# Three of nine weight splits of the second feed-forward layer moved from ScalarE and VectorE to GpSimd

## The diff under test

Jobs 6 to 8 of fc2 (its rows 1536 to 2303, used in steps 12 to 17 of fc2) leave the shared list. GpSimd does them alone, one after the other, when the attention's outputs have been transposed: each is loaded on GpSimd's own queue into two of the three slots of `att`, scaled in place, rounded to the high half, and subtracted to the low half. The deviations of the second quarter's layer norm come after the first load's issue and before its split; those of the third and fourth quarters come after the last split. TensorE waits for these jobs on GpSimd's semaphore.

```diff
-ADA_JOBS, WP_JOBS, W1_JOBS, W2_JOBS = 10, 3, 4, 9
+ADA_JOBS, WP_JOBS, W1_JOBS, W2_JOBS = 10, 3, 4, 6
...
-LATE_JOBS = {0: 19, 3: 20, 7: 21, 9: 22, 11: 23, 13: 24, 15: 25}
+LATE_JOBS = {0: 19, 3: 20, 7: 21, 9: 22}
...
-        own_jobs = w1_jobs[W1_JOBS:]
+        own_jobs, last_jobs = w1_jobs[W1_JOBS:], w2_jobs[W2_JOBS:]
...
+            def split(j, raw, h, l):
+
                 pool.tensor_scalar(raw, raw, WSCALE, None, ALU.mult).then_inc(own_scaled, 1)
                 pool.wait_ge(own_scaled, j + 1)
                 pool.tensor_copy(h, raw).then_inc(own_high, 1)
                 pool.wait_ge(own_high, j + 1)
                 pool.tensor_tensor(l, raw, h, ALU.subtract).then_inc(own_done, 1)
...
-            for c in range(1, NQ):
+            raw = att[:, 1:3, :]
+            for n, (loads, _, (h, l, _)) in enumerate(last_jobs):
+
+                if n == 0:
+                    pool.wait_ge(att_mm, NQ * KC)
+                else:
+                    pool.wait_ge(own_done, len(own_jobs) + n)
+                pool.dma_start(raw, loads[0][1]).then_inc(last_in, 16)
+                if n == 0:
+                    deviations(NQ + 1)
+                pool.wait_ge(last_in, 16 * (n + 1))
+                split(len(own_jobs) + n, raw, h, l)
+            for c in range(2, NQ):
                 deviations(NQ + c)
...
-                            pe.wait_ge(job_done, W2_FIRST - ADA_JOBS + m // 2 + 1)
+                            if m // 2 < W2_JOBS:
+                                pe.wait_ge(job_done, W2_FIRST - ADA_JOBS + m // 2 + 1)
+                            else:
+                                pe.wait_ge(own_done, len(own_jobs) + m // 2 - W2_JOBS + 1)
```

More of the change, by code:

```diff
@@ L268, in block_kernel @@
         own_in = [sem("own_in0"), sem("own_in1")]
+        last_in = sem("last_in")
         own_scaled, own_high, own_done = (sem(n) for n in ("own_scaled", "own_high", "own_done"))
@@ L659, in load @@
                     pool.dma_start(own_room(j, rows, src), src).then_inc(own_in[j % 2], 16)
+            def split(j, raw, h, l):
+                pool.tensor_scalar(raw, raw, WSCALE, None, ALU.mult).then_inc(own_scaled, 1)
+                pool.wait_ge(own_scaled, j + 1)
+                pool.tensor_copy(h, raw).then_inc(own_high, 1)
+                pool.wait_ge(own_high, j + 1)
+                pool.tensor_tensor(l, raw, h, ALU.subtract).then_inc(own_done, 1)
             load(0)
@@ L667, in _ @@
                 pool.wait_ge(own_in[j % 2], 16 * (j // 2 + 1))
[L668 to L672, removed]
+                split(j, raw, h, l)
                 if j + 2 < len(own_jobs):
```

## The computation

```python
ada = silu(c) @ ada_w + ada_b          # six vectors of D
shift_msa, scale_msa, gate_msa, shift_mlp, scale_mlp, gate_mlp = split(ada, 6)
qkv = modulate(layernorm(x), shift_msa, scale_msa) @ qkv_w + qkv_b
# attention in each token, between its 16 heads as grouped in the reference
x = x + gate_msa * (attention(qkv) @ proj_w + proj_b)
h = gelu(modulate(layernorm(x), shift_mlp, scale_mlp) @ fc1_w + fc1_b)
x = x + gate_mlp * (h @ fc2_w + fc2_b)
```

```python
q, k, v = qkv[:, :, 0], qkv[:, :, 1], qkv[:, :, 2]
attn = softmax(einsum('nthd,ntkd->nthk', q * scale, k))
out = einsum('nthk,ntkd->nthd', attn, v).transpose(0, 2, 1, 3).reshape(n, t, d)
```

## The kernel as it stood

| | before |
|---|---|
| time, median of 3 runs | 471.61 us (470.22 to 472.31) |
| the profiled execution's own time | 474.73 us |
| its span on the slowest core | 473.2 us |
| spans of the eight cores | 461.4 to 473.2 us |
| TensorE busy | 418.4 us (88%) |
| VectorE busy | 267.1 us (56%) |
| ScalarE busy | 187.6 us (40%) |
| GpSimd busy | 106.8 us (23%) |

### One profiled run, no edit

One profiled execution on the slowest core, in us unless ns is written; L12 is line 12 of the kernel. 1 busy time (PEld: TensorE's weight loads), 2 busy tenths in 40 slices (PEclk: granted clock), 3 DMA queues, 4 the chain that ended last, 5 costly groups with the idle time before them and its releaser, 6 DMA issues.

```text
span 473.2 us, 11355 instructions; the slowest of 8 cores (461.4 to 473.2 us)
## 1 busy us (share of the span) xinstructions
PE 418.4 (88%) x3848; PEld 355.9 (75%) x3848; DVE 267.1 (56%) x592; ACT 187.6 (40%) x458; POOL 106.8 (23%) x109
## 2 busy tenths in 40 slices
PE   0389999579798887989899999999999999999995
PEld 0368778469597676878787788888888888888884
DVE  0778857387547958799738565644235432342224
ACT  2146457578447465777542333122111221121110
POOL 4614443044026989402131000000000000000000
PEclk9999999869898889999999999999999999999998
DMA  7997779832845597621001222000001000010001
GB/s 189 318 273 140 105 135 262 228 98 64 176 100 141 133 296 199 155 75 53 1 1 52 60 93 75 21 31 1 2 1 51 1 1 2 1 51 1 0 2 51
DMA packets 30962, 43.10 MB, mean 91 GB/s; under 512 B 3783, under 2 KB 20437, under 8 KB 30778
## 3 DMA queue, kind: packets, MB, share of 16 engines
q1 hardware_dynamic: 24987, 23.61, 20.5%
q0 software_dynamic: 2880, 9.74, 8.0%
q10 hardware_dynamic: 3039, 9.02, 6.6%
HBM read 30.28 MB, written 2.36 MB: 69 GB/s over the span
## 4 chain that ended last, share of the span: by engine, by line
PE 71%; DVE 8%; DMA 7%; issue 6%; ACT 4%; POOL 1%; SPq 1%; DVEq 0%; ACTq 0%; POOLq 0%
PE ps L1151 22%; PE ps L1312 21%; PE ps L1185 13%; PE ps L1277 5%; DMA big<-qkv_out 4%; PE ps L1095 2%; DMA stage_gates<-biases 2%; PE ps L1238 2%; DMA tok<-L_cond_fc_w 2%; DVE qkv_out L924 1%; PE ps L1222 1%; ACT probs_h L779 1%; DVE w_l L860 1%; DVE stats L815 1%; PE ps L1229 1%
## 5 line engine op out<-in xcount | busy, mean ns | idle before, releaser
L1312 PE MATMUL ps<-big 128*128 128x288 f16 x864 | 116.3, 286 | 0.5 <-DVE big L1033 0.5
L804 ACT ACTIVATE big<-ps,f_bias 128x256 f32<-128x256 f32 x72 | 34.1, 474 | 171.9 <-PE ps L1151 168.8
L1312 PEld LDWEIGHTS ps<-big 128*128 128x128 f16 x864 | 84.4, 98 | 20.2 <-issue 0.7
L1185 PE MATMUL ps<-xh,big 128*128 128x256 f16 (+1 forms) x504 | 78.1, 291 | 15.7 <-DVE qkv_out L924 14.4
L1031 DVE CAST big<-big 128x256 f16<-128x256 f32 x72 | 21.0, 292 | 99.8 <-ACT big L804 99.8
L1185 PEld LDWEIGHTS ps<-xh,big 128*128 128x128 f16 (+1 forms) x504 | 51.1, 105 | 26.6 <-issue 18.3
L1151 PE MATMUL ps<-xh,w_h 128*128 128x256 f16 x360 | 62.8, 273 | 0.2 <-issue 0.2
L1151 PE MATMUL ps<-xh,w_l 128*128 128x256 f16 x360 | 58.9, 273 | 0.0
L1151 PE MATMUL ps<-xl,w_h 128*128 128x256 f16 x288 | 43.2, 273 | 0.0
L1151 PEld LDWEIGHTS ps<-xh,w_h 128*128 128x128 f16 x360 | 35.2, 98 | 6.1 <-issue 0.3
L924 DVE SCALAR_TENSOR_TENSOR qkv_out<-ps,qkv_out 128x256 f16<-128x256 f32 (+1 forms) x60 | 24.8, 417 | 24.7 <-ACT qkv_out L751 24.5
(11 more groups left out here) (137 smaller groups left out, 668.8 us busy)
## 6 DMA issues: line engine op xcount, KB each, us to landing
big<-qkv_out SPq DMA_DIRECT2D x116, 64.0 KB
stage_gates<-L_cond_fc_w SPq DMA_DIRECT2D x9, 576.0 KB, 3.9
big<-L_cond_qkv_w ACTq DMA_DIRECT2D x7, 640.0 KB, 17.3
tok<-L_cond_fc_w POOLq DMA_DIRECT2D x6, 576.0 KB, 6.1
w_l<-L_cond_ada_w ACTq DMA_DIRECT2D x4, 576.0 KB, 12.7
w_l<-L_cond_ada_w POOLq DMA_DIRECT2D x4, 576.0 KB, 10.5
out<-tok SPq DMA_DIRECT2D x3, 576.0 KB, 2.8
tok<-x_blocks ACTq DMA_DIRECT2D x1, 1152.0 KB, 28.5
```

Source lines behind the costliest of these rows:

```text
L804: act.activation(gelu[:, m % 3, :], ps[:, fc1_bank(m), 0:QT], ACT.Gelu, bias=f_bias[:, m:m + 1], scale=1 / WSCALE).then_inc(gelu_done, 1)
L1185: last = pe.matmul(ps[0:m, bank, 0:QT], wa[:, 0:m], xa[:, quarter(a)], start=(i == 0), stop=(i == PASSES - 1))
L1312: last = pe.matmul(ps[:, 2 * u + k, 0:HALF], ga[:, m % 3, u * P:(u + 1) * P], wa[:, m, k * HALF:(k + 1) * HALF], start=(m == 0 and i == 0) ...
```

## Measured

Run time went up by 2.0%.

| | before | after |
|---|---|---|
| time, median of the runs compared | 470.92 us (467.08 to 472.88, 6 runs) | 479.31 us (477.65 to 483.13, 6 runs) |
| ratio, 95% interval | | 1.0196 [1.0156, 1.0235] |
| the profiled execution | 474.73 us, span 473.2 us | 479.74 us, span 478.2 us |
| first quarter of the feed-forward part | 52.1 or 52.2 us on each core | 59.7 to 64.0 us, mean 61.9 |
| the other three quarters | 166.2 us | 166.2 us |

A forecast was written before the change was run, and what follows sets the result against it. The prediction took TensorE to bound the kernel where the change acts. It summed 471.6 us before, 0 gain and 2.5 us of contention delay to 474.1 us, with a range of 470.6 to 477.4 us.

The forecast's parts named there:

- Taking three jobs off ScalarE and VectorE gains nothing: From 272 to 299 us TensorE is busy 27.00 of 27.00 us, so the gain term is 0.
- The splits are in time for TensorE: GpSimd's three splits run at about 256-264, 270-278 and 284-292 us; TensorE wants them at about 290, 296 and 300 us.
- the predicted starts of the first two splits: GpSimd begins its first split at about 256 us and its second at about 270 us.
- The cost is contention in SBUF on the way to the next turn: GpSimd's first split stretches VectorE's subtraction at 257.21 us and the job behind it, ahead of the low part at 260.14.
- The delay is 2 to 3 us, and later splits cost 0.3 us: Second quarter's turns: 2 to 3 us delay, mostly passed to TensorE; later splits meet slack, cost about 0.3; term 2.5 us.
- The way to the other side: Later load or VectorE slipping between GpSimd's operations; turns' slack absorbs the delay, time stays 471.6 us; chance within 0.5%: 0.41.

## Afterwards

### Why the prediction was wrong

The main cause of the outcome: GpSimd's nine long operations, of 1.15 to 3.45 us each, held VectorE's SBUF operations back until they ended, in the stretch where TensorE waits for VectorE at every turn. TensorE stood 3.17, 3.14 and 3.38 us on the slowest core of the profiled execution and then ran 5.5 us at half its clock. The first quarter of the feed-forward part grew from 52.1 to a mean of 61.9 us and the kernel from 470.92 to 479.31 us.

- *Taking three jobs off ScalarE and VectorE gains nothing, since TensorE is full where they stood.* Right. With the loads and waits in place and the split operations cut to a few columns the kernel took 469.31 us against 469.72 us, no difference that can be measured.
- *The splits are in time for TensorE.* Right. No wait of TensorE for these weights shows, and the predicted starts of the first two splits, counted from the start of fc2, were within 1 us of the real ones (the third began 2.6 us earlier).
- *The cost is contention in SBUF on the way to the next turn.* Right as a mechanism. The Trainium skill, page "SBUF — State Buffer", section "Who interferes with whom", says that VectorE and GpSimd share a pair of ports as an exclusive lock, so that the loser is blocked for the whole instruction. The trace agrees: four VectorE operations ended 0.14 to 0.32 us after the GpSimd operation beside them; and the same work cut into operations a quarter as long, in the same place, took 471.06 us.
- *The delay is 2 to 3 us, and later splits cost 0.3 us.* This step failed: the term was 2.5 us and measured 9.8 us in the quarter and 8.4 us in the kernel. Three things were left out of it.
  1. Which operations wait. The prediction counted those with two operands in SBUF. The normalization ahead of the first turn has one large operand in SBUF, and it took 3.89 us in place of 1.07 us: the first stall of 3.17 us. The order of the code makes the two meet: both the normalization and GpSimd's first scaling follow GpSimd's own layer-norm result (they start at 249.78 and 249.90 us). Roundings and the low part of the turn (one operand also) waited too. The same section of the Trainium skill names copy, cast and tensor_scalar as operations that can take the shared pair, and two-input operations in SBUF beside them; the trace agrees, with 1.22 us for a rounding of 0.29 us. The trace before had a hint, a low part of 0.46 us in place of 0.35 us that ended 0.16 us after a GpSimd operation.
  2. Later splits. By the old timetable the turns are nearly over when the second split begins. But the first two stalls pushed the turns about 6 us later, and so into the second split: the third stall, 3.38 us. A delay moved its own victim into the next collision. Nor is the stretch behind the turns as free as was thought: with all three splits moved there, back to back, the kernel still took 476.2 us against 469.72 us; with one split there it took 469.95 us against 470.89 us, no loss.
  3. The clock. After the third stall TensorE's granted clock was 0.50 for 5.5 us, half of which, 2.8 us, is lost. The prediction had no such term. What a fall costs depends on its place. With only one of the three jobs moved, two cores stood the same 3.2 and 3.1 us: the one whose clock stayed at 1.00 took 58.0 us for the quarter, the one whose clock fell to 0.50 behind the second stall took 60.9 us. Where it fell behind the first stall instead, the second stall was 1.46 us in place of 3.14 us and the quarter again took 58.0 us, so that fall cost nothing. The Trainium skill, page "TensorE: Matmul & The Clock Gate", section "What's actually happening", gives these two levels, 1.2 and 2.4 GHz, and idle time as what takes the engine to the lower; the trace agrees, with 25 matmuls in 5.5 us at 0.50 and 45 in 5 us at 0.99.
- *The way to the other side, that the load lands later, or that VectorE's operations slip in between GpSimd's and the slack takes up the delay.* The load was in place in time: GpSimd's first scaling waited for GpSimd's own result, not for it. The rest did not happen with whole splits in the turns. With one split behind the turns the slack took up the delay, and with splits in quarters nearly all of it was gone.

How the loss divides between waits and clock can only be estimated, since no run holds the clock. On core 5 of the changed kernel the clock fell behind the first stall alone, where a fall cost nothing with one job moved. Its quarter took 59.7 us, 7.6 us more than before. By this the waits make about 7.6 us of the mean loss of 9.8 us and the clock about 2.2 us. That is rough, since the third stall differs between the cores (2.64 to 4.15 us).

### What to carry to other kernels

Work moved to GpSimd is not free because GpSimd is idle: while one of its operations ran in SBUF, VectorE's normalizations, roundings, subtractions and weight operations there waited, up to its whole length (statistics and operations on PSUM did not), so ask which chain passes through VectorE at that moment and how much slack it has, and allow for the stretch sliding into the next collision. If it must stand there, cut it into short operations: four times as many, 11.1 us in place of 7.3 us a split, took the loss in the quarter from 9.8 to 1.0 us, which still is no gain (471.06 us against 469.72 us). And ask first whether the engine relieved was holding anything up; here TensorE was full, so even the harmless placement of one job gained nothing (ratio 0.9981 [0.9952, 1.001]).

### What the runs showed of the hardware that was not expected

- Short VectorE operations that waited (0.29 to 0.54 us by themselves) ended 0.14 to 0.32 us after the GpSimd operation beside them, with one or two operands in SBUF; one of 1.35 us ended 1.21 us after it (279.28 against 278.07 us, with the three splits behind the turns). Not every operation with one operand in SBUF waited: the statistics took their usual 1.53 us beside a subtraction of 2.37 us. An operation that reads its first operand from PSUM took its usual 0.47 us beside a GpSimd subtraction of 2.37 us.
- GpSimd waits in its turn. With the splits in quarters a scaling piece that takes 0.93 us elsewhere took 1.68 us beside VectorE's weight operation, which took its usual 1.35 us (core 0, GpSimd and then VectorE):

```profile
252.99 1.68 POOL L679 TENSOR_SCALAR att<-att 128x288 f32<-128x288 f32 x1 [0.16 <-POOL att L679]
252.53 1.35 DVE L897 SCALAR_TENSOR_TENSOR big<-stage_gates,big 128x1152 f16<-128x1152 f32 x1
```

- When GpSimd's operations follow one another closely, VectorE gets about one waiting operation through for each: with the three splits behind the turns, four in a row that take 2.36 us by their undisturbed durations (0.29, 0.43, 1.35 and 0.29 us) took from 272.91 to 282.89 us.
- The same stall of 3.17 us ahead of the first turn was followed by a granted clock of 0.50 on some cores (core 0 of the kernel after, and core 0 with one job moved) and not on others (core 4 of the kernel after, core 7 with one job moved). Shorter stalls were followed by it too: 2.65 us on cores 2 and 6 of the kernel after, and 2.26 us on core 0 with the three splits behind the turns; on core 5 of the kernel after, 2.64 us was not. So the first quarter differed by 4.3 us between cores of one run (59.7 to 64.0 us), where it had differed by 0.1 us before.
